# Decoder layer on eight cores: VectorE's expert picks moved to the head of their step in cross attention

### What is the reference?

```python
x = x + self_attention(layernorm(x))                       # relative position bias, 16 heads
x = x + cross_attention(ctx, ctx, layernorm(x))            # exp feature map, fc_w, fc_b
x = x + expert_ffn(layernorm(x))

# the start of expert_ffn, which the change concerns
logits = einsum('bgtd,des->bgtes', grouped, controller)    # groups of 32 tokens, 32 experts x 4 sets
logits = logits + linspace(0, 1e-6, 32)                    # ties
perm = (logits == max(logits over the tokens of a group))  # the picks
dispatched = einsum('bgtd,bgtes->bgesd', grouped, perm)
```

### What was edited?

In VectorE's program of cross attention the call of `pick_tokens` moves from the end of the loop's body to its head. It is called in one step only, `n == PICK_AT`, which is 39. At that step the calls of `greatest` and `invert` are over (they end with step 31), so what it passes there is `add_output(7)` and `statistics(6)`.

```diff
             greatest(0)
             for n in range(STEPS + TAIL):
+                if n == PICK_AT:
+                    pick_tokens()
                 if n + 1 < STEPS:
                     greatest(n + 1)
                 if n < STEPS:
@@ -1146,8 +1148,6 @@
                         statistics(u)
                 if 0 <= n - NORM_AT < T:
                     normalise(n - NORM_AT)
-                if n == PICK_AT:
-                    pick_tokens()
```

### What does the profiler show before the change?

The page is one execution under the profiler, slowest core; times in us unless marked ns, Lnnn a source line. Parts: engine busy times, 40 slices in busy tenths (PEclk is TensorE's granted clock), DMA queues, the critical chain, the costliest instruction groups (busy, mean ns, idle before and its releaser), DMA issues. The chain is left out here.

```text
span 468.1 us, 8898 instructions; the slowest of 8 cores (464.6 to 468.1 us)
## 1 busy us (share of the span) xinstructions
PE 431.9 (92%) x2980; PEld 325.9 (70%) x2980; DVE 306.2 (65%) x696; ACT 306.1 (65%) x882; POOL 98.3 (21%) x100
## 2 busy tenths in 40 slices
PE   7799999999999999997968899999896879999995
PEld 6578886867777686864445577777774646999962
DVE  4666488888888798685587456555522734444895
ACT  1635388888888888885597866666320546888750
POOL 2332200141132010102263433444200632000000
PEclk9999999999999999999987999999999899999998
DMA  7787915765877556100062850000000023869324
GB/s 197 225 179 200 193 39 142 199 141 125 178 167 177 134 128 140 41 1 1 21 209 81 238 164 17 2 2 1 1 1 0 29 85 90 243 155 234 90 80 147
DMA packets 41739, 52.63 MB, mean 112 GB/s; under 512 B 5743, under 2 KB 25327, under 8 KB 41695
## 3 DMA queue, kind: packets, MB, share of 16 engines
q1 hardware_dynamic: 39391, 49.96, 42.5%
q10 hardware_dynamic: 2304, 2.10, 1.3%
HBM read 33.17 MB, written 2.10 MB: 75 GB/s over the span
## 5 line engine op out<-in xcount | busy, mean ns | idle before, releaser
L688 ACT ACTIVATE sa_prob<-sa_prob,sa_top 128x512 f32<-128x512 f32 x128 | 91.8, 719 | 19.2 <-DVE sa_top L591 18.6
L591 DVE CUSTOM_DVE_ANT_0 sa_prob<-sa_ps_s,sa_bias 128x512 f32<-128x512 f32 x128 | 84.7, 686 | 18.5 <-PE sa_ps_s L384 13.8
L394 PEld LDWEIGHTS sa_ps_t<-shared_ident,sa_prob 128*128 128x128 f32 x512 | 61.8, 140 | 23.5 <-ACT sa_prob L688 7.6
L394 PE MATMUL sa_ps_t<-shared_ident,sa_prob 128*128 128x128 f32 x512 | 76.9, 274 | 0.7 <-ACT shared_y L529 0.7
L1170 ACT ACTIVATE ca_prob<-ca_ps_s,ca_ntop 128x120 f32<-128x120 f32 x128 | 44.5, 363 | 26.6 <-DVE ca_ntop L1092 26.2
L384 PE MATMUL sa_ps_s<-sa_stack 128*128 128x512 f32 x128 | 60.3, 473 | 0.0
L1012 PE MATMUL ca_ps_fc<-ca_fc_split,ca_oT 128*128 128x512 f32 x192 | 52.5, 412 | 0.0
L529 DVE COPY shared_y<-sa_ps_t 128x512 f32<-128x512 f32 x62 | 42.7, 689 | 13.7 <-PE sa_ps_t L394 13.6
L529 ACT COPY shared_y<-sa_ps_t 128x512 f32<-128x512 f32 x66 | 37.7, 578 | 15.4 <-PE sa_ps_t L394 14.6
L918 POOL TENSOR_TENSOR ca_prob<-ca_prob,ca_rtotal 128x480 f32<-128x480 f32 x32 | 31.6, 988 | 55.6 <-DVE ca_rtotal L1098 55.6
L340 PE MATMUL sa_ps_m<-early_xT_high,sa_w_parts 128*128 128x512 f32 x128 | 40.4, 396 | 1.8 <-DVE sa_xT_low L614 1.8
(11 more groups left out here) (155 smaller groups left out, 784.8 us busy)
## 6 DMA issues: line engine op xcount, KB each, us to landing
sa_stack<-sa_split SPq DMA_DIRECT2D x128, 128.0 KB, 2.4
sa_bias<-in_skewed SPq DMA_DIRECT2D x16, 448.0 KB, 6.1
late_f<-in_f SPq DMA_DIRECT2D x48, 128.0 KB, 3.9
shared_y<-in_f SPq DMA_DIRECT2D x24, 256.0 KB, 4.8
late_f<-in_f SPq DMA_DIRECT2D x16, 256.0 KB, 6.2
ca_fc<-in_fc SPq DMA_DIRECT2D x4, 512.0 KB, 7.6
out<-tokens ACTq DMA_DIRECT2D x16, 128.0 KB, 1.9
tokens<-in_x SPq DMA_DIRECT2D x4, 256.0 KB, 4.0
```

The source lines that it names most:

```text
L394: tr = nc.tensor.transpose(ps_t[m % 3][:, t * P:(t + 1) * P], prob[:, h % PROBS, t, j * P:(j + 1) * P], ident[:])
L591: nc.vector.tensor_tensor_reduce(prob[:, hh % PROBS, t, :], ps_s[n % 3][:], bias[:, h % BIASES, off:off + L], -1.0, -LOWEST, ALU.add, ALU.min,
L688: nc.scalar.activation(tile, tile, ACT.Exp, bias=top[:, n % (2 * T):n % (2 * T) + 1], scale=-1.0, accum_out=total[:, cc, t, a:a + 1]).then ...
```

### How fast was the old version?

| | |
|---|---|
| time, median of 2 runs | 490.16 us (490.12 to 490.2) |
| profiled execution, its own time | 469.85 us |
| span of its slowest core (all cores) | 468.1 us (464.6 to 468.1) |
| TensorE busy in the span | 431.9 us, 92% |
| VectorE busy | 306.2 us, 65% |
| ScalarE busy | 306.1 us, 65% |
| GpSimd busy | 98.3 us, 21% |
| mean granted clock of TensorE, by core | 0.978 to 0.989 |

### Faster or slower?

New time over old: 0.9932, so faster.

| | before | after |
|---|---|---|
| time, median | 471.08 us (11 runs) | 466.85 us (12 runs) |
| ratio to before, 95% interval | | 0.9932 (0.9914 to 0.995) |
| profiled execution, its own time | 469.85 us | 467.18 us |
| span of its slowest core (all cores) | 468.1 us (464.6 to 468.1) | 465.3 us (463.3 to 465.3) |
| mean granted clock, by core | 0.978 to 0.989 | 0.982 to 0.993 |

The kernel became 0.68% faster, some 3.2 us of 470, and the interval stays clear of 1. The medians are over all executions, but the ratio leaves out those in which some cores ran at a lower clock: executions of the kernel before of 490.77 to 492.12 us show two cores at 0.916 to 0.924 of it, one of the kernel after of 487.52 us shows two at 0.927, and the 490.16 us known before the change, for which no clocks are on record, lies with them by its time.

What follows compares the result with a forecast made beforehand. The core waits for VectorE ending cross attention, then the experts' TensorE-VectorE chain bounds it. 490.16 - 2.1 = 488.1 us with the low clock, 486.7 with all of the second gain; forecast 487.2 between them, range 486.0 to 488.7.

Steps and rivals of the forecast that it cites:

- the level that the sum started from: Whole kernel: the forecast subtracted its gains from a time before the change of 490.16 us.
- The picks lie wholly on the path: End of cross attention: only VectorE's picks, 359.62 to 361.74, are waited for; moving them starts everything behind 2.1 us earlier.
- They fit into the hole ahead of the addition: VectorE's 8.34 us idle before the last output's addition: picks run about 352.9 to 355.0, 3.4 us before it can start.
- The clock stays up: Start of the experts' block: with TensorE idle about 1.6 us instead of 3.69, its clock stays up; chance 0.6.
- At most 1.4 us from it, bounded by GpSimd: Second sequence's normalisation, starting at 368.07: full clock gains at most 1.4 us, until GpSimd's rstd ending at 366.64 bounds it.
- The low clock moves onto dense matmuls: Experts' matmuls: 6 us more at half speed would cost about 3 us, giving 491.1 us; no separate chance given.

### Why the prediction missed the time and had the change right

**The main cause of the measured gain.** VectorE made the experts' picks (for each expert, the token of a group with the largest logit), 2.1 us of work, behind the last output's addition, while all other engines waited for the end of cross attention. Moved ahead of the addition they fall into VectorE's wait for the last 24 matmuls, and the experts' block begins 2.04 us earlier on every core. TensorE's idle time there falls from 3.69 to 1.65 us, and its clock no longer drops, which brings the next step of the chain, a normalisation, a further 1.0 us forward in the mean of the cores (0.6 to 1.4). The time fell to 0.9932 of before (0.9914 to 0.995), about 3.2 us of 470.

**The step that failed: the level that the sum started from.** To forecast the time after the change, the prediction subtracted from the timed 490.16 us ("490.16 - 2.1 = 488.1 with the low clock as before, 486.7 with all of the second gain") and gave 487.2 us, with a range from 486.0 to 488.7. The kernel before takes 471.08 us in the median of 11 runs, and the kernel after 466.85. The sign stood beside it: the profiled execution had taken 469.85 us, 1.75 us more than its slowest core's span of 468.1. A time of 490.16 belongs to a span some 20 us longer, which that trace doesn't hold (a later execution of 490.96 us had one of 489.0). All durations of the sum were read in an execution of 469.85 us, and from there the same sum gives 467.75 with the first gain alone and 466.35 with both; the measured median lies between. The prediction took the gap of 20 us for a property of the timing, and its narrow range left no room for the other level. The change that it forecast, 487.2 of 490.16 or a ratio of 0.9940, lies within the measured interval.

**The picks lie wholly on the path: held.** The prediction said that nothing but the picks held up the experts' block, so that moving them brings all of their 2.1 us; measured are 2.04. The run in which the picks were made early and then a second time at the old place took 0.9993 of the time of before (0.9971 to 1.0015): what counts is the work behind the addition, not how early the picks are there.

**They fit into the hole ahead of the addition: held.** VectorE was idle for 8.34 us before the last output's addition, and the picks were to be made there, at about 352.9 to 355.0 us; the trace has 353.39 to 355.53 on a core that came to this stretch 0.57 us later, and 3.46 us of idle time behind it.

**The clock stays up: held.** That TensorE's clock stays up behind an idle time of about 1.6 us was given a chance of 0.6. After the change the granted clock is 1.00 in the first six microseconds of the experts' block, on every core, where it had been 0.55 on the slowest core, behind 3.69 us of idle time, and up to 0.72 on others; on the slowest core the four transpositions at their head take 0.63 us instead of 1.09. The Trainium skill, page "TensorE: Matmul & The Clock Gate", section "Part 1: The HAM clock gate (the "warmup" mystery)", has the array at 1.2 GHz after idling and at 2.4 GHz when busy; the trace agrees, with 0.55 of the clock (nearly all of the stretch at the lower of the two) behind the idle time of 3.69 us, and the full clock behind 1.65. That this shortens the path, and doesn't only look better, was shown without the change: in the kernel before, with the picks left late and 20 idle-filling transpositions on TensorE the clock was full, the normalisation came 4.62 us after the first transposition instead of 5.17 to 6.00, and the kernel took 0.9955 of the time of before (0.9935 to 0.9976).

**At most 1.4 us from it, bounded by GpSimd: held.** The normalisation of the second sequence was to gain at most 1.4 us by the full clock, until GpSimd's rstd (the reciprocal deviation that it multiplies by) holds it up. On the three cores where it came 6.00 us after the first transposition the gain was 1.38, and the normalisation is now released by rstd on GpSimd, 0.18 us after VectorE became free for it on the slowest core. The mean over the cores is 1.01 us, since five of the eight lost less to the clock before.

**The low clock moves onto dense matmuls: seen on one core of eight.** This was the prediction's way to a slower kernel, by about 3 us. From 390 to 454 us, most of the experts' layers, all eight cores show the full clock, before and after. One core after the change had a low stretch from 368 to 374 us, which cost it 1.1 us (below); that the change caused it isn't shown.

### What carries over to other kernels?

Where all engines meet at the end of a stage, look at what the last engine does behind its last wait, and move what doesn't depend on that wait into the idle time ahead of it: here 2.1 us of work became free, with 3.46 us to spare. Where that also shortens TensorE's idle time, read the granted clock behind it, as it can be worth half as much again (here 1.0 us beside 2.04); matmuls that nobody reads in the hole test it. Before predicting a time, set the timed value beside the profiled execution's own: where they differ by 4%, as 490.16 and 469.85 us did here, the durations and the level come from executions that aren't alike, and a sum that mixes them needs a reason. Here the trace's level was the one that later runs confirmed, with a median of 471.08 us.

### What was not expected of the hardware?

In the kernel before with 20 transpositions added at the end of cross attention, the last 74 us, where the engine's work was untouched, took 0.9 us less in the mean of the cores. The last stage, matmuls of 32 columns of weights with waits for VectorE in between, has low stretches of the clock of its own. The windows of its end, the kernel before first and the one with 20 transpositions second, core 0 of each (columns as above):

```profile
454.00:466.00 12.00, 8.07 (x96) 3.20 (x96) 8.93 (x21) 0.00 (x0) 0.00 (x0) 0.86 0.44 148
```

```profile
454.00:466.00 12.00, 5.15 (x80) 2.28 (x80) 7.05 (x16) 0.00 (x0) 0.00 (x0) 1.00 0.46 153
```

Core 0 lost clock there before and not with the transpositions, though other cores of that kernel still did. Up to this stage nothing differs: from the first hidden layer to its first matmul every core took 57.65 to 57.67 us, in all of these kernels. Its own matmuls then took 11.7 to 11.8 us on cores where the clock stayed at 1.00, and 13.0 to 13.4 where it was 0.87 in the mean. The clock stayed up on one core of eight before, on three after the change and on two with the picks made twice. The kernel with 20 transpositions had four such cores in the execution of the table and one in another, where the last 74 us were 0.7 us shorter all the same, as less time passed behind the last matmul (2.95 us against 3.63 before). So the 0.9 us isn't shown to be an effect of the transpositions, and what decides on which cores the clock falls there stays open.

The clock also fell once with no long idle time in front. After the change core 2 alone shows this window; from the start of its experts' block at 359.08 us until then its TensorE was idle for at most 0.85 us at a time (columns as above):

```profile
368.00:374.00 6.00, 4.83 (x23) 3.69 (x22) 1.23 (x2) 3.74 (x7) 3.96 (x4) 0.75 0.69 175
```

In it eight matmuls took 3.34 us that took 2.25 us on core 3. Core 2 took 26.80 us from the normalisation to the first hidden layer, where the other seven took 25.69 to 25.72: 1.1 us given back on one core.
